# Output projection and routed layer as one software pipeline over 16 tiles, with the last addition on GpSimd

## The diff under test

One block, `output_and_routed`, replaces the two stages. Round k of 20 (16 tiles and a lag of four) works on different steps of different tiles: the output product of tile k, the addition to x and its normalisation of tile k-1, transposes and low factors of tile k-2, softmax and second product of tile k-3, and the last normalisation, addition and store of tile k-4. Every layer norm now takes the same path: statistics on DVE, root and shift on POOL (four small operations per tile in place of two for a branch's result, and a root per tile in place of one for all 16), normalisation on ACT into a buffer of its own, and then the addition. The addition of y to x is a plain one on DVE; that of z to x, the last, is on POOL. Bank y is therefore released by ACT's normalisation. The single transpose banks 0 and 1 and the single banks 6 and 7 replace pairs. Tiles go in order 0 to 15 in place of pairs i, i + 8. The program is unrolled (Python loops), with no hardware loops in this part. The removed lines are those of the functions shown above.

```diff
--- before.py
+++ after.py
@@ -1442,225 +1442,241 @@
 LWORK = BR_AT + 16
-def output(nc, m, s, dram):
...
+def output_and_routed(nc, m, s, dram):
+    woT, low_w = m.f32(WOT_AT, DC * D), m.f32(LOWW_AT, DC * LOW_N)
+    LR = LORA_H * LORA_R
     take = m.taker(LWORK, ARENA)
...
+    two = lambda n: [take(n) for _ in range(2)]
+    o_tile, oT, yn = two(D), two(D), two(D)
+    xn, xT, zn = two(D), two(D), two(D)
+    ls, lsT, e, score = two(P), two(P), two(LORA_H), two(LORA_H)
+    peak, total, share = two(1), two(1), two(1)
+    ones = take(P)[0:1, :]
+    stats, mv, var, mean, rstd, shift = ({c: two(n) for c in "yxz"} for n in (6, 2, 1, 1, 1, 1))
     o_all = m.f32(O_AT, GROUPS * SEQ_TILES * GQ * HD).rearrange("p (b k t c) -> p b k t c", b=BATCH, k=KV, t=SEQ_TILES)
...
+    o_bank, x_bank, y_bank, low_bank, ls_bank, z_bank = m.banks[0], m.banks[1], m.banks[2:4], m.banks[4:6], m.banks[6], m.banks[7]
+    gathered, o_turned, oT_ready = [s(f"e_gathered{b}") for b in range(2)], s("e_o_turned"), s("e_oT")
+    made = {c: s(f"e_made_{c}") for c in "yz"}
+    stats_ready, rstd_ready, normal_ready = ({c: s(f"e_{n}_{c}") for c in "yxz"} for n in ("stats", "rstd", "normal"))
+    x_turned, xT_ready, low_made = s("e_x_turned"), s("e_xT"), s("e_low_made")
+    peak_ready, e_ready, ls_ready, ls_turned, lsT_ready = s("e_peak"), s("e_e"), s("e_ls"), s("e_ls_turned"), s("e_lsT")
+    ones_ready, added, stored = s("e_ones"), s("e_added"), s("e_stored")
     dve_seq, pool_seq = Count(s("e_dve_seq")), Count(s("e_pool_seq"))
+    branch_scale = float(LORA_H * 2)
+    LAG_X, LAG_NORMED, LAG_LOW, LAG_LS, LAG_Z = 1, 1, 2, 3, 4
+    def rounds():
+        return range(TILES + LAG_Z)
+    def holds(k):
+        return 0 <= k < TILES
     with nc.Block() as block:
         @block.sync
         def _(sp):
...
+            def gather(k):
+                b, t = divmod(k, SEQ_TILES)
+                if k >= 2:
+                    sp.wait_ge(o_turned, k - 1)
+                sp.dma_start(o_tile[k % 2].rearrange("p (k c) -> p k c", k=KV), o_all[:, b, :, t, :]).then_inc(gathered[k % 2], 16)
+            def store(k):
+                sp.wait_ge(added, k + 1)
+                sp.dma_start(dram["out"][k * P:(k + 1) * P, :], m.x(k)).then_inc(stored, 16)
+            for k in range(2):
+                gather(k)
+            for k in rounds():
+                if holds(k + 2):
+                    gather(k + 2)
+                if holds(k - LAG_Z):
+                    store(k - LAG_Z)
+            sp.wait_ge(stored, 16 * TILES)
         @block.tensor
         def _(pe):
...
+            def turn_o(k):
+                pe.wait_ge(gathered[k % 2], k // 2 * 16 + 16)
+                if k >= 1:
+                    pe.wait_ge(oT_ready, k)
                 for dc in range(DC):
...
+                    last = pe.transpose(o_bank[:, dc * P:(dc + 1) * P], o_tile[k % 2][:, dc * P:(dc + 1) * P], m.ident)
+                last.then_inc(o_turned, 1)
+            def feed_o(k):
                 pe.wait_ge(oT_ready, k + 1)
...
+                if k >= 2:
+                    pe.wait_ge(normal_ready["y"], k - 1)
                 for dc in range(DC):
...
+                    last = pe.matmul(y_bank[k % 2][:, :], oT[k % 2][:, dc * P:(dc + 1) * P], woT[:, dc * D:(dc + 1) * D],
                                      start=dc == 0, stop=dc == DC - 1)
...
+                last.then_inc(made["y"], 1)
+            def turn_x(k):
+                pe.wait_ge(normal_ready["x"], k + 1)
+                if k >= 1:
+                    pe.wait_ge(xT_ready, k)
+                for dc in range(DC):
+                    last = pe.transpose(x_bank[:, dc * P:(dc + 1) * P], xn[k % 2][:, dc * P:(dc + 1) * P], m.ident)
+                last.then_inc(x_turned, 1)
+            def low(k):
+                pe.wait_ge(xT_ready, k + 1)
+                if k >= 2:
+                    pe.wait_ge(ls_ready, k - 1)
+                bank = low_bank[k % 2]
+                for dc in range(DC):
+                    pe.matmul(bank[:, 0:LOW_N], xT[k % 2][:, dc * P:(dc + 1) * P], low_w[:, dc * LOW_N:(dc + 1) * LOW_N],
+                              start=dc == 0, stop=False)
+                pe.matmul(bank[:, LR:LOW_N], ones, m.f32(BR_AT, LORA_H)[0:1, :], start=False, stop=True).then_inc(low_made, 1)
+            def turn_ls(k):
+                pe.wait_ge(ls_ready, k + 1)
+                if k >= 1:
+                    pe.wait_ge(lsT_ready, k)
+                pe.transpose(ls_bank[:, 0:LR], ls[k % 2], m.ident).then_inc(ls_turned, 1)
+            def feed_z(k):
+                pe.wait_ge(lsT_ready, k + 1)
+                if k >= 1:
+                    pe.wait_ge(normal_ready["z"], k)
+                pe.matmul(z_bank[:, :], lsT[k % 2], m.f32(LBT_AT, D), start=True, stop=True).then_inc(made["z"], 1)
             pe.wait_ge(m.last_in, 16 * LAST_LOADS)
...
+            pe.wait_ge(ones_ready, 1)
+            turn_o(0)
+            for k in rounds():
+                if holds(k + 1):
+                    turn_o(k + 1)
+                if holds(k - LAG_LOW):
+                    turn_x(k - LAG_LOW)
+                if holds(k):
+                    feed_o(k)
+                if holds(k - LAG_LS):
+                    turn_ls(k - LAG_LS)
+                if holds(k - LAG_LOW):
+                    low(k - LAG_LOW)
+                if holds(k - LAG_LS):
+                    feed_z(k - LAG_LS)
         @block.scalar
         def _(act):
...
+            def keep_o(k):
+                act.wait_ge(o_turned, k + 1)
+                if k >= 2:
+                    act.wait_ge(made["y"], k - 1)
+                act.activation(oT[k % 2], o_bank[:, :], ACT.Copy).then_inc(oT_ready, 1)
+            def normal(c, k, out, x):
+                act.wait_ge(rstd_ready[c], k + 1)
+                act.activation(out[k % 2], x, ACT.Identity, bias=shift[c][k % 2], scale=rstd[c][k % 2]).then_inc(normal_ready[c], 1)
+            def keep_x(k):
+                act.wait_ge(x_turned, k + 1)
+                act.activation(xT[k % 2], x_bank[:, :], ACT.Copy).then_inc(xT_ready, 1)
+            def exponent(k):
+                act.wait_ge(peak_ready, k + 1)
+                act.activation(e[k % 2], low_bank[k % 2][:, LR:LOW_N], ACT.Exp, bias=peak[k % 2], accum_out=total[k % 2]).then_inc(e_ready, 1)
+            def keep_ls(k):
+                act.wait_ge(ls_turned, k + 1)
+                act.activation(lsT[k % 2], ls_bank[:, 0:LR], ACT.Copy).then_inc(lsT_ready, 1)
+            keep_o(0)
+            for k in rounds():
+                if holds(k - LAG_LS):
+                    exponent(k - LAG_LS)
+                if holds(k - LAG_X):
+                    normal("y", k - LAG_X, yn, y_bank[(k - LAG_X) % 2][:, :])
+                if holds(k + 1):
+                    keep_o(k + 1)
+                if holds(k - LAG_LOW):
+                    keep_x(k - LAG_LOW)
+                if holds(k - LAG_Z):
+                    if k - LAG_Z >= 2:
+                        act.wait_ge(added, k - LAG_Z - 1)
+                    normal("z", k - LAG_Z, zn, z_bank[:, :])
+                if holds(k - LAG_NORMED):
+                    normal("x", k - LAG_NORMED, xn, m.x(k - LAG_NORMED))
+                if holds(k - LAG_LS):
+                    keep_ls(k - LAG_LS)
         @block.vector
         def _(dve):
...
+            def statistics(c, k, x):
+                dve_seq.mark(dve.bn_stats(out=stats[c][k % 2], in_=x))
+                dve_seq.wait(dve)
+                dve.bn_aggr(out=mv[c][k % 2], in_=stats[c][k % 2]).then_inc(stats_ready[c], 1)
+            def add_y(k):
+                dve.wait_ge(normal_ready["y"], k + 1)
+                dve_seq.mark(dve.tensor_tensor(out=m.x(k), in0=m.x(k), in1=yn[k % 2], op=ALU.add))
+                dve_seq.wait(dve)
+                statistics("x", k, m.x(k))
+            def shares(k):
+                p = k % 2
+                dve.wait_ge(e_ready, k + 1)
+                dve_seq.mark(dve.reciprocal(share[p], total[p]))
+                dve_seq.wait(dve)
+                dve_seq.mark(dve.tensor_scalar(out=score[p], in0=e[p], scalar1=share[p], scalar2=branch_scale, op0=ALU.mult, op1=ALU.mult))
+                dve_seq.wait(dve)
+                dve.tensor_tensor(out=ls[p].rearrange("p (h r) -> p h r", h=LORA_H), in0=low_bank[p][:, 0:LR].rearrange("p (h r) -> p h r", h=LORA_H),
+                                  in1=score[p].unsqueeze(2).to_broadcast([P, LORA_H, LORA_R]), op=ALU.mult).then_inc(ls_ready, 1)
+            for k in rounds():
+                if holds(k - LAG_LS):
+                    n = k - LAG_LS
+                    dve.wait_ge(low_made, n + 1)
+                    dve.tensor_reduce(out=peak[n % 2], in_=low_bank[n % 2][:, LR:LOW_N], axis=AXX, op=ALU.max, negate=True).then_inc(peak_ready, 1)
+                if holds(k - LAG_Z):
+                    dve.wait_ge(made["z"], k - LAG_Z + 1)
+                    statistics("z", k - LAG_Z, z_bank[:, :])
+                if holds(k - LAG_LS):
```

(104 more changed lines are left out.)

4 lines of the change are left out of this document (removed).

## What the kernel has to compute

```python
# 2048 tokens of 512 = 16 tiles of 128 tokens; everything in f32
x = x + layernorm(o @ wo.T)                    # o: the attention's heads, "output"
xn = layernorm(x)                              # "routed" begins
logits = xn @ Wr.T + br                        # 8 experts
scores = 8 * softmax(logits)
low = xn @ A.T                                 # 8 experts x rank 16 = 128 columns
z = 2 * ((low * scores_per_expert) @ B)        # 128 -> 512
out = x + layernorm(z)
```

## Where the time went without the edit

| what | value |
|---|---|
| time, median of 3 runs | 1584.32 us (1583.66 to 1588.2) |
| profiled execution, its own time | 1586.17 us |
| profiled execution, span | 1584.4 us |
| mean granted TensorE clock | 0.937 of full speed |
| TensorE (PE) busy | 1378.6 us, 87% |
| TensorE weight load (PEld) busy | 725.7 us, 46% |
| VectorE (DVE) busy | 1063.3 us, 67% |
| ScalarE (ACT) busy | 811.2 us, 51% |
| GpSimd (POOL) busy | 418.1 us, 26% |

### Profiler output for the unedited kernel

The page is one execution under the profiler, slowest core; times in us unless marked ns, Lnnn a source line. Parts: engine busy times, 40 slices in busy tenths (PEclk is TensorE's granted clock), DMA queues, the critical chain, the costliest instruction groups (busy, mean ns, idle before and its releaser), DMA issues. The chain is left out here.

```text
span 1584.4 us, 35858 instructions
## 1 busy us (share of the span) xinstructions
PE 1378.6 (87%) x10598; PEld 725.7 (46%) x10598; DVE 1063.3 (67%) x3591; ACT 811.2 (51%) x1518; POOL 418.1 (26%) x1257
## 2 busy tenths in 40 slices
PE   8948999999999697499899898989989899876586
PEld 4413444444444454255455554545555455433254
DVE  5974544544452499588788787878878788625456
ACT  3613414323140376277677676767767677710042
POOL 2640000000000343243343333334334333301111
PEclk9966999999999899599999999999999999989888
DMA  9210000000000055401111000111110110012011
GB/s 345 109 40 0 1 1 0 0 0 0 0 1 0 28 168 155 147 27 37 38 37 37 28 15 35 37 38 37 37 37 6 35 37 12 8 47 53 13 40 66
DMA packets 65100, 69.45 MB, mean 44 GB/s; under 512 B 35214, under 2 KB 53774, under 8 KB 64300
## 3 DMA queue, kind: packets, MB, share of 16 engines
q1 hardware_dynamic: 64940, 67.38, 13.0%
HBM read 36.96 MB, written 19.92 MB: 36 GB/s over the span
## 5 line engine op out<-in xcount | busy, mean ns | idle before, releaser
L1321 DVE TENSOR_REDUCE arena<-bank 128x32 f32<-128x512 f32 (+3 forms) x768 | 394.8, 548 | 111.3 <-PE bank L1168 56.6
L1259 ACT ACTIVATE arena<-bank 128x512 f32<-128x512 f32 x576 | 337.0, 613 | 177.9 <-PE bank L1179 103.4
L1165 PE MATMUL bank<-arena 96*128 96x512 bf16 (+3 forms) x768 | 249.6, 349 | 25.9 <-issue 19.4
L1179 PE MATMUL bank<-arena 123*128 123x512 bf16 x576 | 226.0, 397 | 8.7 <-ACT arena L1259 6.9
L1198 PE MATMUL bank<-arena 128*32 128x128 f32 x4608 | 171.0, 276 | 12.2 <-ACT arena L1259 12.2
L577 PE MATMUL bank<-arena 128*128 128x512 f16 (+1 forms) x704 | 168.1, 381 | 0.0
L205 POOL TENSOR_TENSOR arena<-arena 128x1 f32<-128x1 f32 x64 | 13.6, 213 | 584.7 <-DVE arena L201 583.8
L1417 POOL TENSOR_SCALAR arena<-arena 128x128 bf16<-128x128 bf16 x384 | 142.6, 371 | 46.9 <-DVE arena L1367 23.2
L586 PE MATMUL bank<-arena 128*128 128x512 f32 (+1 forms) x352 | 152.7, 593 | 1.6 <-DVE arena L710 1.6
L649 ACT ACTIVATE arena<-bank 128x512 f32<-128x512 f32 (+1 forms) x88 | 52.5, 596 | 173.8 <-PE bank L574 173.7
L1198 PEld LDWEIGHTS bank<-arena 128*32 128x32 f32 x4608 | 119.5, 109 | 43.0 <-ACT arena L1259 24.7
(11 more groups left out here) (177 smaller groups left out, 2257.2 us busy)
## 6 DMA issues: line engine op xcount, KB each, us to landing
arena<-qk_rows SPq DMA_DIRECT2D x16, 960.0 KB, 5.0
qk_rows<-arena SPq DMA_DIRECT2D x16, 768.0 KB, 4.1
arena<-arena SPq DMA_DIRECT2D x32, 256.0 KB, 2.9
arena<-in_x SPq DMA_DIRECT2D x4, 1024.0 KB, 12.1
out<-arena SPq DMA_DIRECT2D x16, 256.0 KB, 2.0
qk_rows<-arena SPq DMA_DIRECT2D x16, 192.0 KB, 4.6
arena<-in_down_qT SPq DMA_DIRECT2D x1, 2816.0 KB, 25.1
arena<-in_up_qT SPq DMA_DIRECT2D x1, 2752.0 KB, 18.2
```

The source lines that it names most:

```text
L1165: last = pe.matmul(bank[:, 0:k1 - k0], query_aug[st.slot][0:ROWS, h * P:(h + 1) * P], key_aug[st.p][0:ROWS, k0:k1], start=True, stop=not d ...
L1179: last = pe.matmul(bank[:, :], key_aug[st.p][0:KROWS, j * P:(j + 1) * P], query_aug[st.slot][0:KROWS, f * N:(f + 1) * N], start=True, stop ...
L1259: act.activation(probs[u % PROBS], back_bank[u % 2][:, :], ACT.Exp, scale=float(HD) ** -0.5).then_inc(probs_ready, 1)
L1321: dve.tensor_reduce(out=cm[:, h * 64 + k0 // CHUNK:h * 64 + k1 // CHUNK], in_=score_bank[bank_of_score(front, number)][:, 0:k1 - k0].rearr ...
```

## Measured

Run time went down by 2.9%.

The changed kernel takes 1538.54 us (median of 4 runs, 1537.63 to 1540.44) where the kernel before takes 1584.29 us (1583.66 to 1588.2). The ratio is 0.9708, with a 95% interval of 0.969 to 0.9726: 45.8 us less. In the two profiles the part from the first gather of the output layer to the end shrinks from 186.5 us (1397.9 to 1584.4) to 140.7 us (1395.1 to 1535.8), which is 45.8 us as well.

What follows compares the result with a forecast made beforehand. TensorE was taken to bound each round, ScalarE's list adding some tenths: 3 us gather, 20 us first rounds, 99 us for 13 rounds, about 22 us drain, 144 us in place of 186, so 1542, put at 1545 us, range 1533 to 1563.

Steps and rivals of the forecast that it cites:

- What bounds the stages before: Last 186 us: hand-over between engines; output product waits 21.7 us for VectorE, VectorE 61.7 us for products.
- the earlier release of the bank: Output product's bank: the change takes its release off VectorE's long chain; no separate size given.
- TensorE bounds a round: Joined layers: TensorE's matmul work, 113 us at full clock or 7.1 us a tile, should set each round.
- The length of a round: Joined layers: 7.6 us a round, 13 rounds making 99 us.
- the tenths for the list: ScalarE's in-order list: x's normalisation, 0.8 us, before the copy the second product needs, adds some tenths to a round.
- GpSimd's load: POOL, per tile: three roots of 1.4 us with gaps and a 512-column addition of 1.6 us, together 5.8 us.
- VectorE's load: VectorE in the joined layers: a little below its present 97 us, 6 us a tile.
- First rounds and drain: Start and end: 3 us first gather, 20 us rounds 0 to 2, then a drain of about 22 us.
- The sum: First gather to end: 3 + 20 + 99 + about 22 us is 144 us in place of 186, giving 1542 us.
- The allowance of 3 us on top: Whole kernel: 1545 us put in place of the summed 1542 us, for hiccups.
- The way to the other side: POOL slowed by VectorE's traffic and waits between engines stretch rounds to 10.7 us or more, 1586 us; chance of slower 0.03.

## Looking back

### Why the prediction was right

The forecast was 1545 us with a range of 1533 to 1563; the measured time is 1538.54 us against 1584.29 us before. The main cause is the overlap of the two layers: with every other part of the change in place but the second layer started only after the first, the kernel took 1591.02 us, and with the overlap 1538.54 us. In between lies TensorE's idle time, which the overlap fills: in the part from the first gather to the end ("the stretch") it was busy for 130.0 of 186.5 us before, for 129.5 of 193.6 us without the overlap, and for 118.7 of 140.7 us with it, from 1430 to 1500 us without a gap and at full clock.

Point by point:

- **What bounds the stages before.** I said that hand-over between engines does, not work, and that the output product waits for VectorE's last step on its bank. That held: the 21.7 us of this wait are 0.0 after. But I named the earlier release of the bank beside the overlap, as if it brought something by itself. Released early but not overlapped, in the form and order of the new kernel, the kernel is slower than before, because each layer's own loop through VectorE, GpSimd and ScalarE (5.2 and 5.3 us a tile) is longer than TensorE's work (4.2 and 3.9 us). What the release is worth within the overlap no run shows.
- **TensorE bounds a round.** Right, but not alone. A second path of equal length runs through ScalarE's in-order list, where a small copy stands behind the normalisation of x. With a quarter of the output product left out the rounds stayed at 6.77 us; with the two ScalarE operations swapped they were 6.72 us; with both they were 5.86 us. I had named this list as an addition of some tenths on top of TensorE's time, where in fact it ties with it.
- **The length of a round.** 7.6 us forecast, 6.76 us measured, 10.7 us too much over 13 rounds (99 us forecast, 88.3 measured between 1420.6 and 1508.9 us). The mis-sized terms are TensorE's work, taken as 7.1 us from each stage's busy time multiplied with its mean clock, where a round that TensorE fills alone takes 6.72 us (measured with the two ScalarE operations swapped), and the tenths for the list, which turned out to be 0.04 us.
- **GpSimd's load.** I forecast 5.8 us a round: three roots of 1.4 us, and 1.6 us for the addition, from 1.19 us for 320 columns (in proportion that would have been 1.9 us). A root takes 1.36 us with its gaps and the addition 1.27 us, so GpSimd is taken for 5.3 us of a round of 6.76. It doesn't bound, as I said. Yet a second addition there cost 7.2 us (1545.75 us), not for its length but because a VectorE step of 0.23 us beside it took 0.58 and 1.02 us in turn.
- **VectorE's load.** I expected it to stay a little below 97 us, 6 us a tile; it is 63.9 us, 4.0 us a tile, since the two wide operations on every branch result (39.6 us for all 32) gave way to one plain addition for y (10.9 us for 16) and none for z. The sum didn't rest on this.
- **First rounds and drain.** 23 us forecast for the gather and rounds 0 to 2, 25.5 us measured; 22 us forecast for the drain, 26.9 us measured (1508.9 to 1535.8 us). The drain was too short in my sum since I followed the last tile alone and not the list order it stands in: the second product of tile 13 waited 2.4 us for a copy that stood behind the last tile's normalisation in ScalarE's list, the granted clock fell to 0.50, and the last tile's transpose stood behind that product, which took 2.07 us in place of 1.12. The swap on ScalarE shortened the stretch by 6.2 us, 4.8 of them here. About 2 of these lie before the product that waited; the other 2.8 us lie behind it, where the same chain of work takes 21.15 us with the clock at 0.50 and 18.3 us with it mostly at full. That is read from two traces; a run with unread products that should have kept the clock up put them in the wrong round (1541.3 us) and decides nothing.
- **The sum.** 23 + 99 + 22 = 144 us against 25.5 + 88.3 + 26.9 = 140.7 us: three errors, of which the largest (10.7 us too much) was made up for in part by the other two (7.4 us too little). That the forecast came within 7 us is partly this luck. The allowance of 3 us on top (1542 to 1545) wasn't needed.
- **What I did not see.** The written-out loops alone, in the old two stages, gave 1577.59 us beside 1584.69 us, 7 us of the 46. Against that, the new form of each layer without the overlap takes 14 us more than this (stretches of 193.6 and 179.5 us), so the overlap had to pay for it, and did with 52.9 us: 186.5 - 7.0 + 14.1 - 52.9 = 140.7. The new form without overlap kept an order of operations made for the overlap, so these 14.1 and 52.9 us belong together; against the old form with its loops written out the rest of the change gained 39 us (1577.59 to 1538.54).
- **The way to the other side.** A round of 10.7 us by contention between GpSimd and VectorE didn't come. The two do hold each other up, though: with the last addition on VectorE a root's power step on GpSimd took 1.03 us in place of 0.55, the rounds 7.24 us and the kernel 1544.71 us.

### What to carry to other kernels

Two dependent layers whose chains leave the bounding engine idle are worth running as one pipeline over tiles, and the estimate is that engine's instructions at full clock; making each layer's own pipeline finer without overlapping them, with the lists in the same order, gained nothing here. After such a change look for the loop that returns to its start one round later through the in-order lists of the other engines: if a short operation that the bounding engine needs stands behind a long one that it doesn't, swap the two: it adds no instruction, and gave 6.6 us here (1538.54 to 1531.89). Test a tie of two bounds by cutting each alone and both together; a cut that gives nothing doesn't clear the other.

### What the runs showed of the hardware

- A VectorE addition of two SBUF operands (0.69 us) that starts just before a GpSimd operation of one column holds it up: 1.03 us in place of 0.55. The other way round, a GpSimd addition (1.28 us) held a VectorE tensor-scalar operation of 8 columns for 1.02 us in place of 0.23, until its own end, while VectorE's statistics passes beside it kept their 0.70 us. The Trainium skill has both cases in "SBUF — State Buffer", section "Who interferes with whom": the two engines share a pair of SBUF ports, and the later one waits. These traces agree where the later one was slowed; which of the page's conditions the operation of 8 columns meets they don't show. The page has the pair held for the whole instruction. By the trace a power step of 0.55 us that started 0.11 us before a VectorE addition didn't hold it up: in the steady rounds of the changed kernel every addition of y took 0.68 us.
- The granted clock fell from 1.00 to 0.50 (the lower level, 1.2 GHz) while TensorE waited 2.4 us in the drain, and the second product of a tile then took 2.07 us; in the kernel with ScalarE's two operations swapped, whose waits there were 0.4 to 1.7 us, it stayed at 1.12 to 1.13 us for all tiles but the last, where it took 1.99 us.
- With hardware loops on five engines a pair of tiles of the second layer took 8.50 us on average, and 8.00 us with the same instructions written out. Part of this is the clock: apart from the slowest pairs, which fell into a longer stretch at the lower clock, it was 7.9 to 8.1 us at a granted clock of 0.96 to 0.97, and 7.8 us at 1.00.
